# Selective-scan block and gated FFN on eight cores: delta*B*u made by TensorE, the product with C moved to GpSimd

**Profiler page.** The page is one execution under the profiler, slowest core; times in us unless marked ns, Lnnn a source line. Parts: engine busy times, 40 slices in busy tenths (PEclk is TensorE's granted clock), DMA queues, the critical chain, the costliest instruction groups (busy, mean ns, idle before and its releaser), DMA issues.

```text
span 202.5 us, 2727 instructions; the slowest of 8 cores (198.4 to 202.5 us)
## 1 busy us (share of the span) xinstructions
PE 130.0 (64%) x868; PEld 98.2 (48%) x868; DVE 159.1 (79%) x241; ACT 117.2 (58%) x285; POOL 92.3 (46%) x79
## 2 busy tenths in 40 slices
PE   7259995991990470091688005156669868999991
PEld 7246853880450240060436003024538756899991
DVE  2153459999699999999999999999999998552005
ACT  2025895788383655945698263745996880184340
POOL 4020005342948573691866798718725912221002
PEclk9859997699597576557569855558999997999999
DMA  5880493849585485464928698350360000000000
GB/s 70 179 275 11 45 230 97 181 103 131 143 206 133 102 193 145 123 171 81 241 81 201 150 246 330 91 121 0 65 142 3 0 0 0 0 3 29 3 0 26
DMA packets 14929, 22.02 MB, mean 109 GB/s; under 512 B 1721, under 2 KB 8122, under 8 KB 14658
## 3 DMA queue, kind: packets, MB, share of 16 engines
q1 hardware_dynamic: 14914, 21.84, 45.6%
HBM read 19.09 MB, written 2.23 MB: 105 GB/s over the span
## 4 chain that ended last, share of the span: by engine, by line
DVE 46%; PE 16%; issue 12%; POOL 3%; DVEq 0%; POOLq 0%
DVE dA L907 24%; DVE prod L918 10%; DVE dA L900 6%; PE bank L1067 5%; PE y L977 3%; PE dA L1067 3%; POOL dbu L557 2%; PE bank L1073 1%; PE dA L1060 1%; DVE stats L734 1%; PE y L1067 1%; PE bank L1060 1%; DVE ffn_a L824 1%; DVE series L804 1%; DVE silu_z L832 1%
## 5 line engine op out<-in xcount | busy, mean ns | idle before, releaser
L557 POOL TENSOR_TENSOR dbu<-delta_and_du_rep,bc_rep 128x1024 f32<-128x1024 f32 (+1 forms) x38 | 72.9, 1930 | 44.1 <-DMA delta_and_du_rep<-delta_and_du 17.7
L692 ACT ACTIVATE dA<-delta_and_du_rep,a_rep 128x256 f32<-128x256 f32 (+1 forms) x152 | 56.3, 417 | 31.2 <-DVE prod L918 31.0
L907 DVE TENSOR_TENSOR_SCAN dA<-dA,dbu 128x1024 f32<-128x1024 f32 (+1 forms) x32 | 64.6, 2019 | 0.0
L918 DVE TENSOR_TENSOR prod<-dA,bc_rep 128x1024 f32<-128x1024 f32 (+1 forms) x40 | 40.2, 1004 | 0.9
L977 PE MATMUL y<-prod,fold 128*32 128x256 f32 (+1 forms) x320 | 24.9, 476 | 15.5 <-DVE prod L918 15.4
L500 POOL TENSOR_TENSOR rstd<-var_eps,minus_half 128x1 f32<-128x1 f32 (+1 forms) x14 | 8.9, 637 | 45.0 <-DVE var_eps L750 45.0
L977 PEld LDWEIGHTS y<-prod,fold 128*32 128x32 f32 x320 | 12.0, 148 | 26.7 <-DVE prod L918 18.3
L1032 PE MATMUL bank<-xn_t,tap_t 128*128 128x256 f32 x64 | 17.2, 428 | 5.7 <-DVE tap_t L850 5.7
L1011 PE MATMUL bank<-zeros 128*128 128x128 f32 x48 | 9.9, 370 | 16.5 <-ACT dt_relu L638 11.4
L588 ACT ACT_TABLE_LOAD x15 | 19.2, 1283 | 1.0 <-PEq L1129 0.7
L973 PE MATMUL y<-u,d_diag 128*128 128x256 f32 (+1 forms) x20 | 7.6, 472 | 18.8 <-DVE silu_z L832 18.8
(11 more groups left out here) (117 smaller groups left out, 193.4 us busy)
## 6 DMA issues: line engine op xcount, KB each, us to landing
delta_and_du_rep<-delta_and_du_rows SPq DMA_DIRECT2D x36, 256.0 KB, 4.9
bc_rep<-b_and_c SPq DMA_DIRECT2D x16, 256.0 KB, 5.6
h_t<-in_h_t_dram SPq DMA_DIRECT2D x2, 1024.0 KB, 10.9
delta_and_du_rows<-delta_and_du SPq DMA_DIRECT2D x3, 512.0 KB, 3.5
tap_t<-in_taps_dram SPq DMA_DIRECT2D x2, 512.0 KB, 7.8
w_t<-in_w_t_dram SPq DMA_DIRECT2D x3, 256.0 KB, 6.9
delta_and_du_rep<-delta_and_du SPq DMA_DIRECT2D x8, 64.0 KB, 3.7
x_tok<-in_x_dram SPq DMA_DIRECT2D x2, 128.0 KB, 5.5
```

The source lines that it names most:

```text
L557: nc.gpsimd.tensor_tensor(part(DB[:, u % NDB, :, :], n), du_, BC[:, s, d, 0:NK, l:l + n], ALU.mult).then_inc(dbu_ready, 1)
L692: i_ = act_fn(state(u)[:, k, :], delta_, ACT.Exp, scale=AR[:, NR * q + r, k:k + 1])
L907: nc.vector.tensor_tensor_scan(a_, a_, b_, 0.0, ALU.mult, ALU.add).then_inc(scan_done, 1)
L918: nc.vector.tensor_tensor(part(PR[:, i % 2, r, :, :], n), state(u), BC[:, s, d, NK:2 * NK, l:l + n], ALU.mult).then_inc(prod_ready, 1)
```

**Starting point.**

| | us |
|---|---|
| time, median of 3 runs | 209.31 (208.83 to 210.25) |
| span of the profiled execution, slowest core | 202.5 |
| DVE (VectorE) busy | 159.1 (79%) |
| PE (TensorE) busy | 130.0 (64%) |
| ACT (ScalarE) busy | 117.2 (58%) |
| POOL (GpSimd) busy | 92.3 (46%) |

**Task.**

```python
dA  = exp(einsum('bld,dn->bldn', delta, A))
dBu = einsum('bld,bln,bld->bldn', delta, Bm, u)
def step(h, inputs):
    a, b, c = inputs
    h = a * h + b                                   # the scan along the tokens
    return h, einsum('bdn,bn->bd', h, c)            # the product with C, summed over the 16 states
y = moveaxis(ys, 0, 1) + u * Dp
return y * silu(z) @ out_w.T
# FFN: silu(x w1) * (x w2), gelu(. h1), gelu(. h2), . w3
```

**Patch.** TensorE makes delta*B*u in PSUM. It transposes delta*u to tokens on partitions (`dut`, 4 groups of 64 tokens), B is computed with tokens on partitions (`bt`), and VectorE spreads B onto block diagonals (`diag`, 128x2048 elements for each direction of a sequence). A unit's delta*B*u is then 32 matmuls (16 in a half unit) of 64 rows by 32 columns of weights with 128 moving columns. The decays go to SBUF (three buffers), delta*B*u has two PSUM buffers, the scan writes its states to the product buffer in SBUF, and GpSimd multiplies them there with C, in place, for all units but the last two. B and delta*u no longer pass DRAM. Three of the five comparisons `large` of the softplus go from VectorE to ScalarE, and the warming matmuls between the steps (`warm`) are gone. The orders of all engines are new; among other things b0's FFN stands later.

```diff
-NDB = 3
+NDA = 3
+NDB = 2
+NG = 4
+GT = L // NG
+ON_DVE = (ALL_UNITS - 2, ALL_UNITS - 1)
...
-                 "b0:xT b0:a1 b0:a3 b0:b3 b0:a2 b0:a0 b0:b2 b0:b1 b0:b0 sums7 b0:h1_3 b1:combine ... sums8 b0:h2_3 b0:h2_2 b2:early sums9 ..."
+                 "dbu36 b1:combine dbu37 dbu38 sums8 b0:xT dbu39 b0:a2 b0:a3 b0:a0 b0:b2 b0:a1 b0:b1 b0:b3 b0:b0 "
+                 "b2:early sums9 b0:h1_2 b2:combine b0:h1_1 b0:h1_0 b0:h1_3 b1:xT b2:xT b0:h2_3 b0:h2_0 b0:h2_2 b0:h2_1 "
...
-        DB = sb("dbu", [128, NDB, NK, L])
+        DA = sb("decays", [128, NDA, NK * L])
+        DG = sb("b_on_diagonals", [128, 2, NG, NS // 2, GT])
+        DUT = sb("du_t", [128, NQ, NG, 128])
...
-        dA = [ctx.enter_context(nc.psum_tensor(f"dA{i}", [128, NK, L], f32)) for i in range(2)]
+        DB = [ctx.enter_context(nc.psum_tensor(f"dbu{i}", [128, NK, L], f32)) for i in range(NDB)]
...
# GpSimd
-                if u >= NDB:
-                    pool.wait_ge(scan_done, u - NDB + 1)
-                du_ = REP[:, u // NR % NREP, r, 1:2, l:l + n].to_broadcast([128, NK, n])
-                nc.gpsimd.tensor_tensor(part(DB[:, u % NDB, :, :], n), du_, BC[:, s, d, 0:NK, l:l + n],
-                                        ALU.mult).then_inc(dbu_ready, 1)
+                pool.wait_ge(scan_done, u + 1)
+                if goes_on(u):
+
+                    nc.gpsimd.tensor_copy(HS[:, NR * q + r, :], state(u)[:, :, n - 1]).then_inc(state_kept, 1)
+                    pool.wait_ge(state_kept, sum(goes_on(v) for v in range(u + 1)))
+                nc.gpsimd.tensor_tensor(state(u), state(u), CR[:, s, d, :, l:l + n], ALU.mult).then_inc(pool_prod_ready, 1)
...
# ScalarE
+                    act_fn(DUT[:, n, :, :].rearrange("p g c -> p (g c)"), psum(step), ACT.Copy).then_inc(sem_, 1)
...
-                if before(u):
-                    act.wait_ge(prod_ready, before(u)[-1] + 1)
+                if u >= NDA:
+                    act.wait_ge(scan_done, u - NDA + 1)
...
# VectorE
+                nc.vector.tensor_tensor(DG[:, n, :, :, :].rearrange("p g m t -> p (g m) t"),
+                                        eyes[:, :].rearrange("p (a t) -> p a t", a=1).to_broadcast(by),
+                                        psum(f"{st}:bt{n}")[:, 0:NG * NS // 2].rearrange("p (m a) -> p m a", a=1).to_broadcast(by),
+                                        ALU.mult).then_inc(counts("dve", step), 1)
...
-                nc.vector.tensor_tensor_scan(a_, a_, b_, 0.0, ALU.mult, ALU.add).then_inc(scan_done, 1)
+                nc.vector.tensor_tensor_scan(h_, a_, b_, 0.0, ALU.mult, ALU.add).then_inc(scan_done, 1)
...
# TensorE
+            def delta_b_u(u):
+
+                s, q, d, r, l, n = unit(u)
+                if u == 1:
+                    done(pe, "dve", "we")
+                if u >= NDB:
+                    pe.wait_ge(scan_done, u - NDB + 1)
+                if r == 0:
+                    done(pe, "act", f"f{s}:dut{q}")
+                if u == first_of(s, d):
+                    done(pe, "dve", f"f{s}:diag{d}")
+                at = NK // 2 * (L - n)
+                for g in range(l // GT, (l + n) // GT):
+                    for j in range(NJ):
+                        for h in range(2):
+                            rows = slice(GT * h, GT * (h + 1))
+                            o = flat(DB[u % NDB])[DW * j:DW * (j + 1), at + NK // 2 * n * h:at + NK // 2 * n * (h + 1)]
+                            o = o.rearrange("p (k l) -> p k l", l=n)[:, :, GT * g - l:GT * (g + 1) - l]
+                            i_ = mm(o, DUT[rows, q, g, DW * r:DW * (r + 1)], DG[rows, d, g, j:NS // 2:NJ, :],
+                                    start=True, stop=True)
+                i_.then_inc(dbu_ready, 1)
...
+                elif kind == "dut":
+
+                    g = [g for g in GROUPS[s] if n in g][0]
+                    done(pe, "dve" if s == 0 and n < DT else "pool", f"{st}:du{g[0]}")
+                    pe.wait_ge(const_ok, 3)
+                    for g in range(NG):
+                        for h in range(2):
+                            i_ = mm(o[GT * h:GT * (h + 1), 128 * g:128 * (g + 1)], DU[:, n, GT * g:GT * (g + 1)], ident[:, :],
+                                    start=True, stop=True)
```

More of the change, by code:

```diff
@@ L162 @@
-KEYS = ["start"] + [k for u in range(ALL_UNITS) for k in (f"mid{u}", u)] + ["end"]
-ORDER = {"pe": PE_ORDER} | {e: [s for k in KEYS for s in PLACE[e].get(k, [])] for e in PLACE}
+ORDER = {
+    "pe": steps("f0:xT f1:xT f0:conv0 f0:conv1 f1:conv1 f1:conv0 f0:xd0 f0:bt0 f0:dt0 f0:dt1 we f0:conv2 f0:dut0 "
[10 rows of a table added]
+    "act": steps("f0:xT f1:xT f0:silu_u1 f0:silu_u0 tables_exp a_exp tables_silu f1:silu_u0 f1:silu_u1 f0:xd0 "
[15 rows of a table added]
+    "dve": steps("f1:stats f0:stats f1:aggr f0:aggr f0:var f1:var f0:norm f1:norm tap0 tap1 p12 tap2 tap3 f0:diag0 "
[13 rows of a table added]
+    "pool": steps("f1:rstd f0:rstd prod0 prod1 prod2 prod3 f0:du2 f0:mark2 prod4 prod5 prod6 prod7 prod8 prod9 prod10 "
[5 rows of a table added]
+    "sp": steps("c00 cl00 rep_direct dstore01 rep1 affine c01 dstore02 rep2 cl01 c10 rep3 c11 dstore10 rep4 ffn cl10 "
+                 "rep5 dstore12 cl11 rep6 rep7 rep8 rep9 out0 out1 out2"),
+}
@@ L164 @@
+PE_ORDER = ORDER["pe"]
 STREAMS = ("f0", "f1", "b0", "b1", "b2")
@@ L169, in stream @@
         return step[:2]
-    return "scan" if step[:4] in ("sums", "gate") or step[:3] == "dbu" or step[:6] == "tables" else "setup"
+    return "setup" if step in ("a_exp", "a_neg", "p12", "d_diag", "we", "fold", "w3") or step[:3] == "tap" else "scan"
 def value(engine, step):
@@ L238, in unit, with on_pool, products_before @@
     return s, q, q // DT, u % NR, l, n
[L241 to L248, removed]
+def on_pool(u):
+    return u not in ON_DVE
+def products_before(u, pool):
+    return sum(on_pool(v) == pool for v in range(u))
 def goes_on(u):
@@ L289, in build @@
         big = sb("exp_is_large", [128, NQ, L], mybir.dt.uint8)
-        DDU = sb("delta_and_du", [128, SEQS, NQ, 2, L])
+        DEL, DU = sb("delta", [128, SEQS, NQ, L]), sb("du", [128, NQ, L])
         X2T = sb("x2_t", [128, L])
@@ L320, in build @@
         PT = PR[:, 1, 2, 0, :].rearrange("p (d c) -> p d c", d=2)
-        dA = [ctx.enter_context(nc.psum_tensor(f"dA{i}", [128, NK, L], f32)) for i in range(2)]
+        over = FA
+        DB = [ctx.enter_context(nc.psum_tensor(f"dbu{i}", [128, NK, L], f32)) for i in range(NDB)]
         Y = ctx.enter_context(nc.psum_tensor("y", [128, 2, L], f32))
         BANKS = [ctx.enter_context(nc.psum_tensor(f"bank{i}", [128, 2, L], f32)) for i in range(NW)]
-        TAIL_BANKS = [dA[i][:, 2 * h:2 * (h + 1), :] for h in (1, 0) for i in range(2)] + [Y]
+        TAIL_BANKS = [DB[i][:, 2 * h:2 * (h + 1), :] for h in (1, 0) for i in range(NDB)] + [Y]
         def psum(step):
@@ L345, in part, with decays, dbu @@
             return v.rearrange("p k l -> p (k l)")[:, 0:NK * n].rearrange("p (k l) -> p k l", l=n)
+        def decays(u):
+            return DA[:, u % NDA, 0:NK * unit(u)[5]]
+        def dbu(u):
+            n = unit(u)[5]
+            return flat(DB[u % NDB])[:, NK // 2 * (L - n):NK // 2 * (L + n)]
         def state(u):
-            at = [h for _, h in places(u)]
-            return part(dA[u % 2][:, 2 * at[0]:2 * (at[-1] + 1), :], unit(u)[5])
+            return part(PR[:, u // NR % 2, u % NR, :, :], unit(u)[5])
         def flat(v):
-            return v.rearrange("p k l -> p (k l)")
+            return v[:, :, :].rearrange("p k l -> p (k l)")
         x_in = [sem(f"x_in{s}") for s in range(SEQS)]
@@ L361, in build @@
         TAKEN = {(e, k): sem(f"{e}_{k}") for e in ("pe", "act", "dve", "pool") for k in STREAMS + ("setup",)}
-        dA_ready, dbu_ready, dbu_first = sem("dA_ready"), sem("dbu_ready"), sem("dbu_first")
+        dA_ready, dbu_ready = sem("dA_ready"), sem("dbu_ready")
         scan_done, prod_ready, state_kept = sem("scan_done"), sem("prod_ready"), sem("state_kept")
+        pool_prod_ready = sem("pool_prod_ready")
         sums_done, gated = sem("sums_done"), sem("gated")
         rep_first, rep_in = [sem(f"rep_first{r}") for r in range(NEAR, NR)], [sem(f"rep_in{i}") for i in range(NREP)]
-        ddu_out = [{g[0]: sem(f"ddu_out{s}_{g[0]}") for g in GROUPS[s]} for s in range(SEQS)]
-        bc_out = [[sem(f"bc_out{s}_{d}") for d in range(2)] for s in range(SEQS)]
-        bc_in = [[sem(f"bc_in{s}_{d}") for d in range(2)] for s in range(SEQS)]
+        delta_out = [{g[0]: sem(f"delta_out{s}_{g[0]}") for g in GROUPS[s]} for s in range(SEQS)]
+        c_out = [[sem(f"c_out{s}_{d}") for d in range(2)] for s in range(SEQS)]
+        c_in = [[sem(f"c_in{s}_{d}") for d in range(2)] for s in range(SEQS)]
         out_done = sem("out_done")
@@ L453, in _, with out_store @@
             load(w3T[:, :, :], w["w3_t"], w_w3)
[L454 to L483 removed]
+            def out_store(b):
+                s, ts = BACKS[b]
                 done(sp, "pool" if f"b{b}" in RELAXED else "dve", f"b{b}:res_d")
```

(156 more changed lines are left out.)

191 lines of the change are left out of this document (41 added, 150 removed), and 56 rows, old and new, of tables (ORDER, PE_ORDER, PLACE).

**Predicted.** VectorE was taken to bound the kernel from about 45 to 169.5 us, TensorE the tail; 21 us saved in the stretch less 8 us given back is 13 us net, 209.3 - 13 = 196 us, range 185 to 212.

**Outcome.** Change in run time: -2.7%.

| kernel | median of 6 runs, us | range | ratio |
|---|---|---|---|
| before | 209.75 | 206.9 to 210.62 | |
| changed | 205.67 | 203.12 to 212.87 | 0.973 (0.969 to 0.977) |

The change made the kernel 2.7% faster, about 5.7 us, where 13 us had been forecast. The medians take in executions in which one die's cores ran at a lower granted clock; the ratio leaves those out. The profile shown here is of another execution of the changed kernel (203.62 us, span 201.8 us on core 3, the slowest).

The account below looks back on a forecast made before the run.

Parts of the forecast that it names:

- VectorE's work there falls from 124 to about 86 us: Stretch from about 45 to 169.5 us: products and comparisons leave VectorE, some 8 us of diagonals are added.
- the allowance: Same stretch: three engines close together with two PSUM buffers between them, so about 103 us, not 86.
- TensorE's price: 64 weight-load and matmul pairs a full unit: 2.0 us a unit, 64 us in all, at the full clock.
- The slow outcome: Small matmuls at half clock or one after another: 3.9 us a unit, time 225 us or more; slower overall 0.22.
- mostly full clock: TensorE in the scans: being denser, it was expected to run mostly at the full clock.
- The give-back: Behind the last sums: b0's h1 and the rest of h2 no longer hide inside the scans, say 8 us.
- few us of overlap: Behind the last sums: taken off some 10 us of b0's h1 and h2, leaving say 8 us.

**Why the change gave 5.7 us and not 13.**

The forecast was right in direction. It took 21 us off the scans and gave 8 us back behind them. The traces show 15.7 us off, 10.4 us given back behind, and 2.9 us lost ahead of the first scan.

**The cause of the gain: the products left VectorE.** The forecast had VectorE as what bounds the scans, and that held: before, VectorE was busy for 134.8 of the 138.4 us from the first scan to the last sums, with 77.5 us of scans and 40.2 us of products. With delta*B*u left on TensorE and only the products put back on VectorE, the stage grew by 23 us, from 122.7 to 145.9 us, and the kernel took 228.02 us, 11% more than before. TensorE's new work alone gains nothing, as those 145.9 us are more than the 138.4 us before; it only makes GpSimd free for the products. With both on GpSimd, 72.9 and 74.9 us of work would be 148 us by estimate, more than the stage.

**The failed step: "VectorE's work there falls from 124 to about 86 us".** The forecast took 38 us of work off VectorE, allowed 17 us for waits between three engines that lie close together, and so came to 21 us saved. Its stretch began 13 us behind the first scan; measured from the first scan to the last sums, VectorE's busy time fell by only 30.5 us (134.8 to 104.3), and its idle time rose by 14.8 us (3.6 to 18.4). So the allowance, which named no wait, was about right in size, and the work was the term that was mis-sized. The three items that the forecast counted came out, with 38.8 us of products and 5.4 us of comparisons gone and 6.8 us of diagonals added. What it put at nothing is that work which the change does not touch gets longer. Two softplus operations with both inputs in SBUF took 9.3 us while GpSimd multiplied, 4.3 us when it did not, and 4.6 us in the kernel before. The Trainium skill, page "SBUF — State Buffer", section "Summary: rules for kernel authors", states that a VectorE instruction with two SBUF inputs and a GpSimd instruction that reads SBUF do not run side by side, the later one waits. The trace agrees: 1692 and 1412 ns on the mean against 685 and 746 ns. The scans, with one input in PSUM, kept their time (64.6 us before, 63.1 us after). These operations are the larger part of what was missed; the rest lies in several small ones and was not tested.

**One of the waits is named by a run.** The loads of the FFN weights stood ahead of sequence 1's C and delta in the DMA queue; ScalarE waited 9.40 us for delta and GpSimd 9.12 us for C. With the loads moved behind them the scans ran through that place and the stage fell by another 4.4 us, to 118.3 us. This was an order in the whole diff that could have been read before: the kernel before asked for the same 2.5 MB only after all loads that the next units needed.

**TensorE's price was taken too high, without harm.** The forecast took 2.0 us for a unit's delta*B*u, by the pace of the sums, read as 32 weight-load and matmul pairs in 1.00 us. That figure was the length of the window; the whole group took 1.08 us, 34 ns a pair. In the changed kernel 64 pairs took 1.16 us at the full clock:

```profile
55.09 1.16 PE L945 MATMUL dbu<-b_on_diagonals,du_t 64*32 64x128 f32 x64
```

That is 18 ns a pair, where the sums have the same 128 columns but all 128 rows. The Trainium skill, page "TensorE: Matmul & The Clock Gate", section "Part 3: Packing small matmuls — row/col tiling", says that tiles in different rows and columns of the array run together; the trace agrees, as two row halves by four column groups went faster than four column groups. No run here varied the rows alone. The slow outcome that the forecast named, 3.9 us a unit, is out. So is the rival that TensorE, at 83% busy, had become the bound of the scans: VectorE waited for delta*B*u for 5.9 us of the 122.7. With half of these matmuls left out the stage still took 122.2 us, which is a weak test by itself, as the granted clock fell with them from 0.92 to 0.83. The forecast's mostly full clock came true: 0.92 in the stage, against 0.75 before.

**The give-back, forecast at 8 us, was 10.4 us.** The mechanism was as forecast: b0's h1 (7.3 us) and h2 (7.08 us) now follow the last sums, where only half of h2 did. The "few us of overlap" taken off the 10 us were not there. The wait for the norms, 7.8 us before and 8.4 us after, was already filled before, by half of h2, b0's last layer and a part of b1's next one; h1 took their place and they moved behind it. TensorE's busy time behind the last sums rose by 9.9 us. With three quarters of both layers left out and h2 put ahead of the transpositions, the tail (last sums to the end) fell from 41.5 to 34.2 us. With the same work left out but h2 behind them it fell by only 3.6 us, as TensorE waited, then ran at a granted clock of 0.50. b0's output projection came 78.6 us behind the first scan, against 72.2 us before; with the FFN weights loaded later it came at 71.7 us, and the tail stayed at 41.5 us. From there to the last sums 44 us are left, against 66 us before. Whether another order could put h1 back between the scans was not run.

**Not in the sum: the start.** The forecast left the time ahead of the first scan as it was. The first scan came at 34.8 us instead of 31.9 us (medians of eight cores; 34.2 to 36.4 us in the other executions with the new order). Putting sequence 0's norm and convolution first brought 0.7 us, less than those executions differ by. The rest is not settled.

**What stays open.** The stages add up to 2.4 us of gain in the traced executions, the timed ones show 5.7 us. In the executions whose spans were recorded, the time is 1.7 to 2.2 us above the slowest core's span. So the traced execution of before, with a span of 202.5 us, was at about 204.3 us by estimate, against a median of 209.75 us. The granted clock can account for such a difference. In the traced execution all cores of the kernel before had 0.80 to 0.82. In seven others, of 205.89 to 210.29 us, two to six cores had 0.69 to 0.73 and a median span of 205.4 us, the rest 0.78 to 0.83 and 198.4 us. The cores' clocks in the six executions behind the 209.75 us are not on record, so how much of the 5.7 us is owed to them stays open. A sign that part of it is: against 13 executions of the kernel before with all cores at 0.77 to 0.84 (median 206.23 us), the changed kernel with half of the delta*B*u matmuls left out, whose three stages add up to within 1 us of the changed kernel's, had a ratio of 0.988 (0.979 to 0.997), a gain of 2.5 us.

**What to carry to other kernels.**

When an engine is relieved, list what the others are asked to do earlier, and what of the work that stays will share a memory with them: here a burst of loads took 4.4 us, an FFN that had been hidden 10.4 us, and two small operations some 5 us of VectorE, and none of them was in the arithmetic that was moved. In-order queues are read like code: a bulk load that nobody needs yet belongs behind every small load that a waiting unit needs. The same holds for bulk matmuls of a finished part that stand behind the transposition for which a later part waits; ahead of it the tail was 3.7 us shorter, though this was shown only with three quarters of them left out. And leaving work out is a fair test of a bound only if the engine that is freed can use the time: look at its waits and its clock in that run before reading the time.

**What the hardware showed that was not expected.**

- 64-row by 32-column float32 matmuls with 128 moving columns went at 18 ns a weight-load and matmul pair at the full clock, 39 to 42 us busy for 2048 (by core).
- TensorE was busy for 3.18 of 5 us, then waited for 3.69 us; its granted clock went from 1.00 to 0.50, and the next eight records took 3.62 us instead of 1.97. With the work left out, about 10.8 us by the full clock, only 3.6 us came back.
- With half of the delta*B*u matmuls left out, 32 pairs took 1.11 us at a granted clock of 0.50, where 64 had taken 1.16 us at 1.00.
- VectorE's copy_predicated of 512 columns took 2.74 us beside a GpSimd product, and 0.75 us on the mean without one. The full scans took 2269 ns with GpSimd's products beside them and 2280 ns without.
